# One meeting of the engines per stage instead of two, and the context attentions' query loads all issued by SyncE

## The diff under test

Leaving a stage no longer clears its semaphores and no longer makes the engines meet. It appends them to one list, and the next stage clears the list on GpSimd just ahead of its own block. One clear and one meeting stand at the end of the program. In the context attentions the rest loads of groups 2 to 7 move from GpSimd to SyncE, behind the main loads of the same group; GpSimd no longer waits for the last stores of the stage before, ahead of its bias load.

```diff
--- before.py
+++ after.py
@@ -187,20 +187,22 @@
         pool.tensor_tensor(self.X[:, tiles, :], self.X[:, tiles, :], self.rows[:].broadcast_to([P, NT // 8, D]), ALU.add)
 
 
+left_semaphores = []
+
+
 class Stage:
 
 
     def __init__(self, nc, name):
         self.nc, self.name, self.ctx, self.sems = nc, name, ExitStack(), []
+        self.left = left_semaphores
 
     def __enter__(self):
         return self
 
     def __exit__(self, *_):
-        if self.sems:
-
-            self.nc.clear_and_free_semaphores(self.sems)
-            self.nc.all_engine_barrier()
+
+        self.left += self.sems
         self.ctx.close()
 
     def sb(self, name, shape, dt=F32):
@@ -213,7 +215,14 @@
         self.sems.append(self.nc.alloc_semaphore(name=f"{self.name}_{name}"))
         return self.sems[-1]
 
+    def clear_left(self):
+        if self.left:
+            self.nc.clear_and_free_semaphores(self.left)
+            self.left.clear()
+
     def block(self):
+
+        self.clear_left()
         return self.nc.Block()
 
 
@@ -1184,6 +1193,7 @@
                         sp.wait_ge(*scores_from)
                     wait(sp, st_ready, 8 * (g - 3))
                     load(sp, g, 0)
+                    load(sp, g, 1)
 
                 if masked:
                     place_ones(sp, 2)
@@ -1208,9 +1218,6 @@
             def _(pool):
                 for r in range(RING):
                     pool.memset(pr[r][64:P], 0.0).then_inc(padded, 1)
-                pool.wait_ge(*scores_from)
-                for g in (2, 3):
-                    load(pool, g, 1)
                 late_bias.load(pool)
                 for g in range(NG - 1):
                     if 1 <= g <= 4:
@@ -1221,8 +1228,6 @@
                         late_bias.add(pool, 2 * (g - 1) + 1)
                     for dst, src in stores_of(g):
                         pool.dma_start(dst, src).then_inc(stored[g % 3], 16)
-                    if g + 4 < NG:
-                        load(pool, g + 4, 1)
                 for p in range(3):
                     pool.wait_ge(stored[p], (NG - 1 - p + 2) // 3 * H * 16)
 
@@ -2823,6 +2828,8 @@
             narrow_attention_stage(nc, G, "a5", prefetch=w, **around("a5", "t5", "t6", 5), **a16)
             token_stage(nc, G, "t6", w, attn_from=rows_from("a5"), norm="rms", attn=OA, resid=G["Y"], rows_out=ZD, sums=out)
         moe_stage(nc, G, "e6", 2, ZD, out, WT, F=512, w1=A["w1_6"], w3=A["w3_6"], w2=A["w2_6"])
+    g.clear_left()
+    nc.all_engine_barrier()
```

## The program it belongs to

```
x = x + L0_attn(layernorm(x))                 # 16 heads of 16, RoPE, causal
x = x + L0_xattn(layernorm(x), ctx_1024)      # 16 heads of 16, 77 context rows
x = x + L0_ffn(layernorm(x))                  # 8 experts, 1 per token
x = x + L1_attn(layernorm(x))                 # 16 heads of 64
x = x + L1_xattn(layernorm(x), ctx_1024)      # 16 heads of 16, 77 context rows
x = x + L1_ffn(layernorm(x))                  # 16 heads of 16, then 8 experts, 2 per token

def xattn(query, ctx):
    q, k, v = heads(query @ Wq.T + bq), heads(ctx @ Wk.T + bk), heads(ctx @ Wv.T + bv)
    p = softmax(einsum("bhqd,bhkd->bhqk", q, k) / sqrt(16))
    return merge(einsum("bhqk,bhkd->bhqd", p, v)) @ Wo.T + bo
```

## The kernel as it stood

| what | before |
|---|---|
| time, median of 3 runs | 2648.03 us |
| lowest and highest run | 2642.77 and 2648.7 us |
| profiled execution, its own time | 2646.97 us |
| its span | 2645.2 us |
| mean granted clock of TensorE | 0.938 of full speed |
| busy: TensorE, VectorE, ScalarE, GpSimd | 2332.6 (88%), 1566.0 (59%), 1132.4 (43%), 1063.1 (40%) us |
| DMA read and written | 215.59 and 96.83 MB, 118 GB/s |

### Profiler output for the unedited kernel

One profiled execution on the slowest core, in us unless ns is written; L12 is line 12 of the kernel. 1 busy time (PEld: TensorE's weight loads), 2 busy tenths in 40 slices (PEclk: granted clock), 3 DMA queues, 4 the chain that ended last, 5 costly groups with the idle time before them and its releaser, 6 DMA issues. The chain is left out here.

```text
span 2645.2 us, 44817 instructions
## 1 busy us (share of the span) xinstructions
PE 2332.6 (88%) x16148; PEld 1249.3 (47%) x16158; DVE 1566.0 (59%) x2541; ACT 1132.4 (43%) x2060; POOL 1063.1 (40%) x889
## 2 busy tenths in 40 slices
PE   6789988767897997999999999877789999959998
PEld 5533335246795772333333333643622222248887
DVE  5778874664342335666666664356789999562222
ACT  3536665440012332444444444234537777712221
POOL 3521103523441115776767777244620000016665
PEclk8889999788998998999999999988979999969999
DMA  5422213549994562222222221453521211065665
GB/s 149 138 72 67 67 33 88 113 124 291 350 315 147 192 224 79 86 70 89 82 67 85 89 69 54 141 129 86 169 63 37 63 34 38 14 163 162 197 198 139
DMA packets 232366, 315.53 MB, mean 119 GB/s; under 512 B 56069, under 2 KB 173087, under 8 KB 231678
## 3 DMA queue, kind: packets, MB, share of 16 engines
q1 hardware_dynamic: 188940, 236.99, 28.9%
q0 software_dynamic: 37536, 71.11, 11.2%
q10 hardware_dynamic: 5714, 5.11, 0.7%
HBM read 215.59 MB, written 96.83 MB: 118 GB/s over the span
## 5 line engine op out<-in xcount | busy, mean ns | idle before, releaser
L1758 ACT ACTIVATE a_probs<-a_cols 128x512 f32<-128x512 f32 (+3 forms) x896 | 445.3, 549 | 238.5 <-PE a_cols L1694 157.9
L1772 DVE TENSOR_REDUCE a_mxw<-a_rows 128x2 f32<-128x1024 f32 (+1 forms) x448 | 475.6, 1099 | 61.5 <-PE a_rows L1652 38.5
L2225 DVE TENSOR_REDUCE a_mxw<-a_rows 128x2 f32<-128x1024 f32 x248 | 303.6, 1224 | 200.6 <-PE a_rows L2036 197.9
L2204 ACT ACTIVATE a_probs<-a_cols 128x1024 f32<-128x1024 f32 x256 | 261.9, 1025 | 257.0 <-PE a_cols L2081 240.0
L2017 POOL TENSOR_TENSOR a_sums<-a_sums,a_probs 128x1024 f32<-128x1024 f32 x128 | 309.5, 2418 | 101.5 <-ACT a_probs L2204 88.8
L2529 PE MATMUL e_psU<-e_xT,e_w 128*128 128x128 f32 (+1 forms) x1472 | 252.5, 331 | 12.6 <-issue 8.7
L2529 PEld LDWEIGHTS e_psU<-e_xT,e_w 128*128 128x128 f32 x1472 | 229.2, 194 | 33.4 <-issue 12.4
L2017 POOL TENSOR_TENSOR a_sums<-a_probs 128x1024 f32<-128x1024 f32 x64 | 150.4, 2350 | 83.5 <-ACT a_probs L2204 83.5
L1694 PE MATMUL a_cols<-a_qs,a_ks 50*128 50x512 bf16 (+7 forms) x1120 | 171.6, 359 | 4.4 <-ACT a_probs L1758 4.3
L2543 PE MATMUL e_psD<-e_w,e_h 128*128 128x256 f32 x736 | 173.7, 379 | 0.0
L1616 POOL DMA_DIRECT2D attn_scratch<-a_on x40 | 19.2, 487 | 354.9 <-DVE a_on L1810 354.9
(11 more groups left out here) (330 smaller groups left out, 3773.2 us busy)
## 6 DMA issues: line engine op xcount, KB each, us to landing
e_w<-in_w SPq DMA_DIRECT2D x46, 1024.0 KB
e_w<-in_w SPq DMA_DIRECT2D x69, 512.0 KB
qk_wide_scratch<-t_f SPq DMA_DIRECT2D x32, 512.0 KB
a_qs<-q_scratch SPq DMA_DIRECT2D x168, 64.0 KB, 2.3
vw_scratch<-t_v SPq DMA_DIRECT2D x8, 1040.0 KB, 4.7
g_first_rows<-attn_scratch SPq DMA_DIRECT2D x32, 256.0 KB, 3.2
qk_wide_bf_scratch<-t_fb POOLq DMA_DIRECT2D x32, 256.0 KB, 3.0
g_first_rows<-attn_wide_scratch SPq DMA_DIRECT2D x8, 1024.0 KB, 5.4
```

Source lines behind the costliest of these rows:

```text
L1758: act.activation(pr[ug % RING][:, 2 * hp + e, c0:512], psC[(2 * at + e) % 3][:, 0:512 - c0], ACT.Exp, scale=scale).then_inc(ex_done, 1)
L1772: dve.tensor_reduce(mxw[w][:, a, hp, :, t % 4:t % 4 + 1], src[:, :, 0:n], AX.X, ALU.max).then_inc(s_free, 1)
L2204: act.activation(pr[i][:], psC[i % 2][:], ACT.Exp, scale=scale).then_inc(ex_done, 1)
L2225: dve.tensor_reduce(mxw[:, j % 2, :, j // 2:j // 2 + 1], src[:], AX.X, ALU.max).then_inc(s_free, 1)
```

## Measured

The kernel now needs 0.88% less time.

| what | before | after |
|---|---|---|
| time, median | 2647.9 us (4 runs) | 2626.07 us (4 runs, 2622.03 to 2630.0) |
| ratio, with its 95% interval | | 0.9912 [0.9887, 0.9937] |
| profiled execution, its own time | 2646.97 us | 2622.03 us |
| its span | 2645.2 us | 2620.3 us |
| GpSimd busy | 1063.1 us | 1028.6 us |

The medians differ by 21.8 us, the ratio gives 23.3 us (16.7 to 29.9), the two profiled executions differ by 24.9 us. The forecast was 11 us.

A forecast was written before the change was run, and what follows sets the result against it. The prediction put the recoverable time in meetings between stages, mostly on the path, and TensorE's waits for transfers at the context attentions' starts. 7 + 4 = 11 us gave 2637 us, between 2629 and 2644.

The forecast's parts named there:

- the meetings between stages: At the seams between stages: 17 dropped pairs of meetings at 0.5 us, 8.5 us, mostly on the path; 7 us counted.
- seams that might be hidden behind a transfer: Seams where a transfer or table load ends as late as the meeting does: 1.5 us taken off the 8.5 us.
- the two context attentions: At their starts, TensorE waits 2.74 and 2.11 us while GpSimd's twelve loads fill the DMA engines; 2 us per stage, 4 us.
- The rival, that SyncE would be crowded by six more issues per group: Six extra SyncE issues delay each of 16 groups about 1.2 us, 19 us against 7 won: 2660 us; chance of slower 0.05.

## Review

### Why the prediction was right in its direction and too small by half

The forecast was 2637 us, from 7 us for the meetings between stages and 4 us for the two context attentions. The kernel took 2626 us: 21.8 us less than before by the medians, ratio 0.9912 [0.9887, 0.9937]. **The main cause is two gains: the dropped meetings, 8.7 us in the traces, and the context attentions, which became 9.0 and 3.8 us shorter, 12.8 us in all, because GpSimd no longer issues 36 loads in each.** The second was priced at 4 us, a third of its size, and that is the step that failed: the start of the stages was undersized, and GpSimd's drain at their ends was left out. Each part alone, in a kernel of its own, gave about half: 12.2 us for the meetings and 11.9 us for the loads, both within about 4 us.

1. **The dropped meetings: right, a little too cautious.** One clear with its meeting was read as 0.5 us, 17 of them as 8.5 us, less 1.5 us for seams that might be hidden behind a transfer. In the trace of before, the 16 seams between stages sum to 8.70 us (a seam goes from the release at the end of a block, the moment at which its meeting lets all engines go on, to the release by the second meeting), and after the change each stage starts at the release that ends the one before. With the meetings alone dropped, and the loads left on GpSimd, the kernel took 2636.8 us against 2647.3, ratio 0.9954 [0.9937, 0.9970], which is 8 to 17 us. The seventeenth dropped meeting, at the end of the program, gave nothing: the time behind the last block was 1.33 us before and 1.39 us after. The clear, now on GpSimd behind the release, puts its first work in the first context attention 0.50 us behind the release instead of 0.07 us, and the trace shows no engine that waits for that work.

2. **The start of the context attention: the mechanism was right, the size was not.** The forecast said that twelve loads on GpSimd's queue kept the DMA engines busy while TensorE waited for the row maxima and for the next group's rows, and it took 2 us out of the two idle times, 2.74 and 2.11 us, that stand directly in front of two TensorE rows. But each of these delays also holds up what comes behind it, the lateness of the second row contains the first one, and TensorE's granted clock fell from 1.00 (2.4 GHz) to 0.50 (1.2 GHz) while it idled and stayed there for 10.2 us; after the change it was 1.00 in that stretch, and the first two products by columns took 0.41 us together instead of 0.65. How the gain divides between the waits and the clock was not measured. Counted from the release, the rows of group 2 came at 18.75 us before and at 13.3 us after, so the first context attention was 5.5 us ahead there, and all engines reached the end of their work 6.2 us earlier (GpSimd at 73.7 against 79.8 us). In the second one this was 0.9 us: before the change its first product by columns had no idle time in front of it, so the rows of the first stage did not speak for both. The cause shows in the transfers: the six loads that TensorE waited for took 6.6 us each before and 2.3 us after, and the DMA share over twelve microseconds was 1.07 and 0.58. With only the first twelve of the 36 moved loads (the rest halves of groups 2 and 3) put back on GpSimd, the same loads took 6.1 us, the share was 1.06, and TensorE idled 3.1 us in front of the same row. The Trainium skill says of this, in "DMA: Bandwidth & Descriptors", section "Queues, rings and completion order", that each DMA engine serves the queues it has work for in turn, a packet at a time. The trace agrees as far as it goes: a transfer on SyncE's queue became nearly three times as long while GpSimd's queue held twelve others.

3. **GpSimd's drain at the end of a block: left out, and worth 5.7 us.** The forecast looked at the second meeting between two stages and not at what the first one, at the end of the block, waits for. When GpSimd leaves a context attention it drains, and this took 5.36 us after 65 DMAs and 2.42 us after 29. Before the change that drain ended 2.8 us after every other engine had reached the meeting in the first stage, and 2.9 us in the second; after it, just ahead of the last of them. So of the 2.94 us by which each drain shrank, 2.8 and 2.9 us were on the path. With 36 useless DMAs of 64 bytes added to the changed kernel, behind the stores of the first six groups, the drain was 5.36 us again and the two stages were 4.3 and 2.5 us longer. So in these stages it goes by the number of DMAs that GpSimd issued and not by their bytes, and it was on the path. The row was to be seen before the change: the end of the first context attention, at 555.6 us, is 3 us behind the drains of SyncE and ScalarE, which start at 552.5 us.

4. **The sum.** 8.7 us of seams, 2.8 + 2.9 = 5.7 us of drains, and 6.2 and 0.9 us up to them make 21.5 us, beside 21.8 us measured by the medians. That the two are so close is in part luck, as the ratio allows 16.7 to 29.9 us and other stages differ by up to 1.5 us between the two traces. The two profiled executions differ by 24.9 us; of these, 3.3 us are in the last token stage, where the granted clock was 0.74 before and 0.89 after. With the loads alone moved and the meetings doubled it took 40.9 us at 0.83, so about half of the 3.3 us is the clock of one execution; that the rest comes with the change is not excluded.

5. **The rival, that SyncE would be crowded by six more issues per group, did not come about.** SyncE now issues twelve loads in 5.6 us, and a group takes 8 us. In the first context attention the transposes of the maxima of groups 2 to 7 stand 8.25 us apart on the mean before ((68.01 - 26.75) / 5, counted from the release) and 8.08 us after ((61.92 - 21.52) / 5).

Open: how much of the gain of the start the second context attention has. Its six main loads of group 2 took 4.0 us before and 2.4 us after, but from 10 to 21 us behind the release TensorE's clock was 0.84 before and 0.50 after, and the rows of group 2 came at 15.2 us in both. With the loads alone moved the clock was 0.96 there and these rows came at 12.9 us. In the changed kernel with the useless DMAs, and with the first twelve loads put back on GpSimd, the clock was 0.52 and 0.50 there, so the low clock is not that of one execution; what holds it low is not shown. The stage's length was 84.4 and 87.4 us with all 36 loads on GpSimd and 80.6 and 82.3 us with all of them on SyncE, two executions each, which differ among themselves by more than the 0.9 us in question.

### What to carry to other kernels

When loads move from one issuing engine to another, look at three places: the transfers that share the DMA engines with them at a stage's start, the issuing engine's own time, and what that engine does at the end of the block. An idle time in front of one row is not what the wait costs; compare when that row comes after the stage's release, and which clock TensorE was granted there. Of a meeting, read who arrives last and what that engine does just before: an engine without work can still be the last one.

### What the runs showed of the hardware that was not expected

GpSimd's drain at the end of a block took 82 to 86 ns for each DMA that it had issued in the block, in these blocks of the kernels that were run, whose DMAs are all of the plain kind (DMA_DIRECT2D):

| GpSimd DMAs in the block | 14 | 29 | 35 | 41 | 53 | 54 | 65 | 65, of which 36 of 64 bytes |
|---|---|---|---|---|---|---|---|---|
| drain, us | 1.20 | 2.42 | 2.92 | 3.40 | 4.38 | 4.46 | 5.36 | 5.36 |

Between 29 and 65 DMAs it grows by 2.94 / 36 = 82 ns each, with DMAs that had all landed (the last one 0.17 us ahead of the drain in the first context attention). The count is no rule for every block. The wide token stage, t3, issues 32 DMAs of the plain kind on GpSimd and its drain took 0.23 us; the expert stages, with 69 and 138 indirect DMAs and one plain one each, have 7.54 and 6.34 us; the long self attention of the second layer, with one DMA and 200 tensor operations on GpSimd, has 2.44 us; and the context projections, with none, have 5.14 us. What sets these apart was not tried, so the mechanism stays open.

In the first long self attention the drain costs nothing, as there GpSimd is done 20 us before the others (400.0 against 423.1 us). In the token stage behind the second context attention, t5, it is still on the path: with 35 DMAs it ended 1.9 us behind the other engines before the change and 2.5 us after.
